# A first expert tile of one image computed while the other image is routed, on one Trainium2 core

## What was changed

A first tile of 3 blocks (384 places) of expert 0 takes tokens of the first image alone. Its places come from a small table of their own, built after the first half of routing, and its rows are gathered from the first image's stored half. Its two layers are issued among the matmuls of the second half's routing. The rank counter of expert 0 starts at -384 and is raised to 0 after the first image if it is below, so the general table holds what is left over from tile 1 on. The split of expert 0's weights moves into steps 9 to 15 of attention; the weights of expert 1 are loaded earlier and the second bias later. Logits and ranks of the first image are issued earlier. The scores of the chosen experts are normalised by GpSimd instead of VectorE. Buffers and PSUM banks are laid out anew. One `keep_busy(7)` becomes `keep_busy(14, 3)`, and most of those behind it fall away.

```diff
-TMAX = BLOCKS // 2
+TMAX = BLOCKS // 2 + 1
 WIDE = 3
 TILE = WIDE * P
 TILES = TMAX + 3
+EARLY = WIDE * P
+EARLY_COLS = WIDE + 1
+MID = (P - 1) / 2
...
-        O_STEP = [9, 10, 14, 15]
+        O_STEP = [9, 10, 13, 14]
+        SPLIT_STEP = {9: 0, 10: 1, 11: 2, 12: 3, 13: 4, 14: 5, 15: 6}
...
-            sp.wait_ge(pv_ready, GROUPS)
-            sp.dma_start(b2b[:, :], b2_d.partition_broadcast(P)).then_inc(bias_loaded, 16)
+            sp.wait_ge(pv_ready, GROUPS - 1)
+            load_expert(sp, 1)
...
+                pool.wait_ge(expd, half + 1)
+                pool.wait_ge(sel_ready, half + 1)
+                then(pool.tensor_tensor(total[:, 0:4, :], gate[:, :, 0:4].rearrange("p i e -> p e i"),
...
             for g in range(GROUPS):
                 inverse_std(g)
                 token_norm(g)
-            for half in range(2):
-                expert_scores(half)
-                row_hots(half)
+                if g == 1:
+                    expert_scores(0)
+            def gather_early():
+                pool.wait_ge(early_slots, 1)
+                pool.wait_ge(xs_stored, 16)
+                for i in range(WIDE):
+                    pool.indirect_dma_start(xg[:, i, :], None, xs_d[0:HALF * P, :],
+                                            bass.IndirectOffsetOnAxis(ap=early_in[:, i:i + 1], axis=0)
+                                            ).then_inc(early_gathered, 16)
+            gather_early()
+            row_hots(0)
+            expert_scores(1)
+            row_hots(1)
...
             keep_scores(0)
             move_scores(0)
             pool.wait_ge(xg_turned, 1)
+            pool.wait_ge(slots_ready, 1)
+            pool.wait_ge(xs_stored, 32)
             gather(1)
+            pool.wait_ge(bounds_ready, 2)
             pool.wait_ge(slots_ready, 2)
             pool.wait_ge(x1_stored, 16)
+            pool.wait_ge(y_added, 16)
...
+            tile(0, 0, 0, WIDE)
+            t0, odd0 = 1, 1
...
+                yield apart_of(0)
                 for i in range(1, ACT_HOTS[half]):
                     apart_of(i)
-                    hot_of(i - 1)
-                    if half == 0 and i == 5:
-                        gate_exp(1)
...
             for step in range(NBLK + 1):
+                if step == NBLK:
+                    xt_copy(0)
+                    xt_copy(1)
                 if step:
                     pt_high(step - 1, 0)
                     pt_high(step - 1, 1)
                 if step < NBLK:
                     exp_row(step)
-                if step - 1 in O_STEP[:3]:
+                if step in SPLIT_STEP:
+                    w_high(SPLIT_STEP[step])
+                if step - 1 in O_STEP:
                     squares(O_STEP.index(step - 1))
+                if step == NBLK:
+                    token_norm(1)
                 if step in (8, 12, 16):
                     ctx_high(step // 4 - 2)
                 if step == 12:
                     token_norm(0)
-                if step == 13:
-                    xt_copy(0)
-                    xt_copy(1)
-            squares(3)
-            squares(4)
-            ctx_high(3)
-            token_norm(1)
-            squares(5)
+            w_high(HJ - 1)
             xt_copy(2)
             xt_copy(3)
+            squares(4)
+            squares(5)
+            gate_exp(0)
+            ctx_high(3)
             token_norm(2)
             squares(6)
             squares(7)
-            gate_exp(0)
             xt_copy(4)
             xt_copy(5)
             token_norm(3)
+            hots = row_hots(0)
+            next(hots)
+            next(hots)
             xt_copy(6)
             xt_copy(7)
-            row_hots(0)
-            for k in range(3):
-                w_high(k)
-            row_hots(1)
+            for _ in range(4):
+                next(hots)
+            gate_exp(1)
+            act.activation(warm[:, :], eps_c[:, :], ACT.Gelu)
+            x_high(0)
+            for _ in hots:
+                pass
+            act.wait_ge(bias_loaded, 32)
+            gelu(0, 0, 0, TILE, 0)
+            gelu(0, 0, 1, TILE, 1)
+            hots = row_hots(1)
+            next(hots)
+            next(hots)
+            gelu(0, 0, 2, TILE, 2)
+            next(hots)
+            next(hots)
+            gelu(0, 0, 3, TILE, 0)
+            for _ in hots:
+                pass
+            gelu(0, 0, 4, TILE, 1)
             act.wait_ge(inv_ready, 2)
-            act.activation(slot_t[:, :], banks[:, INV_BANK, 0:P], ACT.Copy).then_inc(inv_taken, 1)
-            act.activation(warm[:, :], eps_c[:, :], ACT.Gelu)
-            for k in range(3, HJ):
-                w_high(k)
-            def x_high(n):
-                act.wait_ge(xg_turned, n + 1)
-                act.activation(x_hi[:, :, :], banks[:, 6:8, 0:TILE], ACT.Copy
-                               ).then_inc(xhi_done, 1)
+            act.activation(slot_t[:, :, :], banks[:, INV_BANK, 0:2 * P].rearrange("p (k n) -> p k n", k=2), ACT.Copy
+                           ).then_inc(inv_taken, 1)
+            for j in range(5, HJ):
+                gelu(0, 0, j, TILE, j % EARLY_RING)
...
+                if half == 0:
+                    then(dve.tensor_scalar(run[1][:, 0:1], run[1][:, 0:1], -MID, None, ALU.max))
...
+            def early_hots():
+                dve.wait_ge(rq_ready, 1)
+                dve.wait_ge(pv_ready, GROUPS)
+                then(dve.tensor_tensor(early_pos[:, :], posf[:, 0, :], posf[:, 1, :], ALU.min))
+                dve.tensor_tensor(early_block[:, :], qf[:, 0, :], qf[:, 1, :], ALU.min).then_inc(dve_step, 1)
+                steps[0] += 1
+                dve.wait_ge(dve_step, steps[0])
+                then(dve.scalar_tensor_tensor(early_row[:, :], early_block[:, :], float(-P), early_pos[:, :],
+                                              ALU.mult, ALU.add))
+                dve.tensor_tensor(early_r[:, :, :], iota_mid[:, :].unsqueeze(1).broadcast_to([P, HALF, P]),
+                                  early_row[:, :].unsqueeze(2).broadcast_to([P, HALF, P]), ALU.is_equal
+                                  ).then_inc(early_hot, 1)
+                four = [P, HALF, EARLY_COLS]
+                then(dve.tensor_tensor(early_one[:, :, :], early_name[:, :].unsqueeze(1).broadcast_to(four),
+                                       early_block[:, :].unsqueeze(2).broadcast_to(four), ALU.is_equal))
+                dve.tensor_tensor(early_q[:, :, :], early_one[:, :, :],
+                                  token_id[:, 0:HALF].unsqueeze(2).broadcast_to(four), ALU.mult
+                                  ).then_inc(early_hot, 1)
+            def early_rows():
+                dve.wait_ge(early_placed, 1)
+                table = banks[:, EARLY_BANK, 0:WIDE]
+                dve.tensor_scalar(early_in[:, :], table, -1.0, 0.0, ALU.add, ALU.max).then_inc(early_slots, 1)
+                then(dve.scalar_tensor_tensor(early_empty[:, :], table, 0.0, spare_row[:, 0, :],
+                                              ALU.is_equal, ALU.mult))
+                dve.scalar_tensor_tensor(early_out[:, :], table, -1.0, early_empty[:, :], ALU.add, ALU.add
+                                         ).then_inc(early_slots, 1)
+            def w_low(k):
+                c = slice(k * PIECE, (k + 1) * PIECE)
+                dve.wait_ge(whi_done, k + 1)
+                dve.tensor_tensor(w_lo[0][:, c], w_raw[0][:, c], w_hi[0][:, c].bitcast(F32),
+                                  ALU.subtract).then_inc(w_split, 1)
+            def x_low(n):
+                dve.wait_ge(xhi_done, n + 1)
+                dve.tensor_tensor(x_lo[:, :, :], banks[:, 6:8, 0:TILE], x_hi[:, :, :].bitcast(F32),
+                                  ALU.subtract).then_inc(x_split, 1)
+            def h_low(t, j, w):
+                dve.wait_ge(gelu_done, t * HJ + (j + 1 + RING))
+                dve.wait_ge(l2_done, t * HJ + (j + 1))
+                dve.tensor_tensor(h_lo[:, j, 0:w], h_raw[j % RING][:, 0:w], h_hi[:, j, 0:w].bitcast(F32),
+                                  ALU.subtract).then_inc(h_split, 1)
...
+                if step in SPLIT_STEP:
+                    w_low(SPLIT_STEP[step])
+            w_low(HJ - 1)
+            for n in (4, 5):
+                out_taken(n)
+                out_rows(n)
+            route_tops(0)
+            route_experts(0)
             context_low(3)
-            out_rows(5)
             for n in (6, 7):
                 out_taken(n)
                 out_rows(n)
-            for half in range(2):
-                route_gates(half)
-                route_ranks(half)
-                hots(half, (len(REST[0]), 2)[half])
-            meanwhile(dve.scalar_tensor_tensor(blocks_i[:, 0, :], run[2][:, :], float(P - 1), run[0][:, :],
+            route_ranks(0)
+            route_places(0)
+            early_hots()
+            column_hots(0, 0)
+            early_rows()
+            for n in range(len(REST[0])):
+                row_hot(0, n)
+            column_hots(0, 1)
```

(177 more changed lines are left out.)

256 lines of the change are left out of this document (114 added, 142 removed).

## The computation

```python
x = x + _L0_conv_ref(_ln_c(x), ...)          # 1x1 convs, softmax attention, 128 channels
t = _to_tokens(x)                            # (2, 1024, 256)
t = t + _L0_ffn_ref(_ln_t(t), Wg, W1, b1, W2, b2)

def _L0_ffn_ref(x, Wg, W1, b1, W2, b2):
    gate = jax.nn.softmax(xt @ Wg, axis=-1)
    topv, topi = jax.lax.top_k(gate, K)                          # K = 2 of E = 8
    topv = topv / (jnp.sum(topv, axis=-1, keepdims=True) + 1e-06)
    scores = jnp.zeros((T, E), dtype=xt.dtype).at[jnp.arange(T)[:, None], topi].set(topv)
    for e in range(E):
        h = jax.nn.gelu(xt @ W1[e] + b1[e], approximate=False)
        ye = h @ W2[e] + b2[e]
        out = out + ye * scores[:, e:e + 1]
```

## Baseline

| what | value |
|---|---|
| time, median of 3 runs | 394.83 us (394.52 to 395.97) |
| the profiled execution, span of its trace | 391.8 us |
| TensorE matmuls busy | 358.1 us, 91% |
| VectorE busy | 257.1 us, 66% |
| ScalarE busy | 253.7 us, 65% |
| GpSimd busy | 180.8 us, 46% |
| mean granted TensorE clock | 0.974 |

### Its profile

The page is one execution under the profiler, slowest core; times in us unless marked ns, Lnnn a source line. Parts: engine busy times, 40 slices in busy tenths (PEclk is TensorE's granted clock), DMA queues, the critical chain, the costliest instruction groups (busy, mean ns, idle before and its releaser), DMA issues.

```text
span 391.8 us, 8350 instructions
## 1 busy us (share of the span) xinstructions
PE 358.1 (91%) x2500; PEld 324.4 (83%) x2501; DVE 257.1 (66%) x650; ACT 253.7 (65%) x555; POOL 180.8 (46%) x233
## 2 busy tenths in 40 slices
PE   5989978999999988799999999999999999999950
PEld 4435456888788977799999999999999999999950
DVE  5859378688676899466539556894467764944530
ACT  1496557668666777486559656887568865875520
POOL 5800000002005555505776765777566547756562
PEclk9999999999999968999999999999999999999995
DMA  7810000000003377523833483375733734333342
GB/s 266 281 47 2 0 1 2 0 2 0 0 3 109 119 297 252 195 90 94 234 67 46 107 229 56 59 238 118 224 66 57 228 68 69 55 56 61 51 63 32
DMA packets 22966, 38.63 MB, mean 99 GB/s; under 512 B 2576, under 2 KB 17296, under 8 KB 22800
## 3 DMA queue, kind: packets, MB, share of 16 engines
q1 hardware_dynamic: 14896, 25.41, 19.1%
q0 software_dynamic: 8032, 12.82, 18.4%
HBM read 28.85 MB, written 9.37 MB: 98 GB/s over the span
## 4 chain that ended last, share of the span: by engine, by line
PE 74%; DVE 10%; ACT 5%; issue 4%; POOL 4%; DMA 1%; POOLq 0%; DVEq 0%; ACTq 0%
PE banks L1287 12%; PE banks L1289 12%; PE banks L1288 12%; PE banks L1627 9%; PE banks L1631 9%; PE banks L1629 8%; PE banks L1402 3%; PE banks L1325 3%; PE banks L1586 2%; ACT prob L683 2%; POOL xg L531 1%; DVE expx L924 1%; ACT pt_hi L692 1%; PE banks L1472 1%; DVE hot_q L1087 1%
## 5 line engine op out<-in xcount | busy, mean ns | idle before, releaser
L826 ACT ACTIVATE h_raw<-banks,b1t 128x256 f32<-128x256 f32 (+1 forms) x136 | 68.1, 501 | 64.4 <-PE banks L1289 64.4
L1233 DVE TENSOR_TENSOR h_lo<-h_raw,h_hi 128x256 fp32r<-128x256 f32 (+1 forms) x136 | 58.7, 439 | 65.8 <-ACT h_hi L829 64.6
L1627 PE MATMUL banks<-w_hi,h_hi 128*128 128x256 f32 x288 | 83.0, 288 | 0.5 <-DVE h_lo L1233 0.5
L1631 PE MATMUL banks<-w_hi,h_lo 128*128 128x256 f32 x288 | 81.4, 283 | 0.0
L1629 PE MATMUL banks<-w_lo,h_hi 128*128 128x256 f32 x288 | 81.4, 283 | 0.0
L579 POOL DMA_INDIRECT out_rows<-y_out,idx_out x36 | 65.8, 1827 | 32.5 <-DVE y_out L1224 22.3
L1287 PE MATMUL banks<-x_hi,w_hi 128*128 128x256 f32 (+1 forms) x272 | 79.0, 290 | 0.5 <-DVE x_lo L1263 0.5
L1289 PE MATMUL banks<-x_hi,w_lo 128*128 128x256 f32 (+1 forms) x272 | 78.6, 289 | 0.0
L1288 PE MATMUL banks<-x_lo,w_hi 128*128 128x256 f32 (+1 forms) x272 | 78.6, 289 | 0.0
L531 POOL DMA_INDIRECT xg<-xn_rows,idx_in x57 | 59.3, 1041 | 27.8 <-POOL idx_in L525 16.3
L829 ACT ACTIVATE h_hi<-banks,b1t 128x256 fp32r<-128x256 f32 (+1 forms) x136 | 68.1, 501 | 0.0
(11 more groups left out here) (220 smaller groups left out, 661.4 us busy)
## 6 DMA issues: line engine op xcount, KB each, us to landing
w_raw<-in_w SPq DMA_DIRECT2D x16, 1024.0 KB, 7.9
xn_rows<-xn SPq DMA_DIRECT2D x2, 1056.0 KB, 4.7
x<-in_x_tok SPq DMA_DIRECT2D x4, 512.0 KB, 6.2
out_rows<-x SPq DMA_DIRECT2D x1, 2048.0 KB, 9.3
b2b<-in_b SPq DMA_DIRECT2D x1, 1024.0 KB, 4.8
xg<-xn_rows,idx_in POOLq DMA_INDIRECT x57, 3.3
out_rows<-y_out,idx_out POOLq DMA_INDIRECT x36, 3.9
out_rows<-x POOLq DMA_DIRECT2D x1, 384.0 KB, 3.2
```

The source lines that it names most:

```text
L826: act.activation(h_raw[j % RING][:, 0:w], banks[:, j % RING, 0:w], ACT.Gelu, bias=bias)
L1233: dve.tensor_tensor(h_lo[:, j, 0:w], h_raw[j % RING][:, 0:w], h_hi[:, j, 0:w].bitcast(F32), ALU.subtract).then_inc(h_split, 1)
L1627: pe.matmul(out, h_hi[:, j, r], w_hi[e % 2][:, c], start=j == 0 and i < 2, stop=False, skip_group_check=width == WIDE)
L1631: ins = pe.matmul(out, h_lo[:, j, r], w_hi[e % 2][:, c], start=False, stop=j == HJ - 1, skip_group_check=width == WIDE)
```

## Measured

| kernel | median | all runs | mean granted clock |
|---|---|---|---|
| before | 394.84 us | 394.52 to 395.97 | 0.974 (profiled run) |
| changed | 409.52 us | 407.71, 409.17, 409.87, 414.15 | 0.938 to 0.955 |

A forecast was written before the change was run, and what follows sets the result against it. VectorE-heavy routing sets the time up to the first expert tile, TensorE bounds behind it; 19.0 us saved, less 9.8 for the later next tile and 1 for splits within attention, gains about 8: 386.5 us (381 to 392.5).

The forecast's parts named there:

- 19.0 us off behind routing: Behind routing, TensorE-bound: a well-filled early tile takes three of seven blocks of experts 0 and 1 away, saving 19.0 us.
- The hand-over to the second tile: Between the early tile and the next: output taken, rows turned and split, put at 3 us.
- the start of the next tile: First general tile behind routing: forecast to begin near 172 us instead of 162.2, costing 9.8 us.
- the early tile's first product: Start of the early tile during the second image's routing, forecast near 144 us.
- the first image's positions come 4 us ahead of 134.7: Routing of the first image: row positions, ready near 134.7 us before, estimated to be ready 4 us earlier.
- 7.9 us from the indices to the turned rows: Ahead of the early tile: index copy to first turned rows takes 7.9 us, as in the kernel before (152.67 to 160.62).
- 1.6 more to the first product: Ahead of the early tile: 1.6 us from the first turned rows to the tile's start, as in the kernel before.
- forecast as 28 us: Early tile's start to next tile's: 19.0 us own work, 3 routing matmuls, 3 queue waiting, 3 hand-over.
- 3 us for waiting in these queues: Within the early tile: 3 us of waiting in ScalarE's and VectorE's queues, which carry one-hots and GELUs together.
- where the forecast had 25: Early tile from first to last product: 19.0 us own work, 3 of routing's matmuls, 3 of queue waiting.
- The prediction's own way to the other side: Second image's routing delayed on full VectorE, early tile poorly filled: next tile near 178, about 398 us; slower had chance 0.09.

## Looking back

### Why the prediction was wrong

It forecast 386.5 us (381 to 392.5), faster; the changed kernel took 409.5 against 394.8.

**What held.** The forecast took 19.0 us off behind routing, one tile of three blocks of expert 0, without added blocks. The traces have 36 blocks before and after, and the general tiles take 211.3 us after and 229.6 before: 18.3 us. The hand-over to the second tile, forecast as 3 us, took 3.8 (192.9 to 196.75).

**The step that failed** is the start of the next tile. It was put near 172 us, 9.8 later than the first tile of before. It was at 196.75, 34.5 later, so 24.7 us later than forecast. With the saving of 18.3 that makes the loss of 16.2 us.

Of the 24.7 us, 16.2 had gone by the early tile's first product, put near 144 us and measured at 160.2. The forecast let the first image's positions come 4 us ahead of 134.7, for no reason that it gives; they came at 138.7. It took 7.9 us from the indices to the turned rows and 1.6 more to the first product from the kernel before, where TensorE had only fillers to do; with the other image's routing in the same queues it was 11.8 and 5.6. The other 8.5 us went between that product and the next tile, forecast as 28 us and measured as 36.5, where the early tile waited for a load.

Against the kernel before, the loss has these parts:

1. *The main cause of the loss, as its largest single part: the early tile waited for a load that it did not need yet.* `b2b` now lies in the memory of the turned tokens, so its load can only be issued behind the second image's logits; in SyncE's order it also stands behind the store that takes the second image's scores. It was issued at 161.1 us and took 8.4. The early tile's first GELU needs only the first bias, but both loads signalled one semaphore and ScalarE waited for both: 10.7 us of idle. Behind the GELU, in the queues of VectorE and ScalarE, stood the second image's one-hots, so the tile meant to fill routing's time held routing up. Splitting the semaphore, with the rest of the kernel unchanged, took the time to 399.4 and 400.7 us in two runs of four; the other two, at a lower granted clock, took 410.7 and 411.3. In two traces that differ in this alone the early tile's sum moved from 189.2 to 182.1 us and the span from 404.7 to 397.1: 7.6 us. The forecast had 3 us for waiting in these queues and never asked when the bias arrives, though the diff moves its load. The Trainium skill says in "Perfetto Trace Analysis", section "Tensor Engine Instruction (MATMUL, LD_WEIGHTS)", that ScalarE, VectorE and GpSimd work their queues strictly in order; the trace agrees, with 8.0 us of idle VectorE ahead of one-hots whose operands were ready.

2. *The start of the kernel, not in the forecast.* Four constant operations on VectorE ahead of the first normalisation cost 1.0 us, and attention began at 56.1 us instead of 52.9. Moving them behind attention gave a median of 406.5, 3.0 us less. Only the 1.0 is certain, since the clock of that stretch differs from execution to execution.

3. *The early tile starts late even without both.* With the two mended the kernel took 398.8 and 402.0 us in its two runs at the higher clock, still more than before, so the wait for the load explains why it lost so much but not why it lost: the next tile starts at 185.8, 23.6 us later than before, for 18.3 saved. That is the 5.3 us between its span of 397.1 and the 391.8 of before. The first image's positions came at 135.6 in that kernel, 26.4 us behind the start of attention's last row maximum where the kernel before had 26.6: nothing was gained, since VectorE still does the second image's rows ahead of them. The early tile's first product came at 157.4 us, not 144: from the early table at 137.9, TensorE's queue has fillers, all the second image's logits, turns and one-hots, at a granted clock of 0.62 from 142.9 to 157.4, and the gathered rows are turned behind them. This part is read from the chain; no experiment took it away. From there the tile took 24.6 us to its last product (157.4 to 182.0), where the forecast had 25: that part was sized right.

The three parts are 7.6, 3.4 (between the traces of the changed kernel and of the one with only the constants moved) and 5.3 us, together 16.3. They must add up to the difference of the two spans, as they are the steps between four traces, and each holds what the clock of its executions did.

**The prediction's own way to the other side**, a second image held up by the early tile's work, had the right direction with 178 us for the next tile and 398 us in all. Its reasons were wrong: the early tile was not poorly filled, and VectorE was not full. It is busy for 9.5 of 15.5 us there after the change, against 14.6 before. It waits for TensorE (7.1 us for the second image's logits) and for the bias.

**What stays open** is the price of the low clock. Three more kernels had both edits and one thing besides. Restoring the old order at the end of attention, with GpSimd's score normalisation moved later, gave 405.0 us and made the second image's logits only 0.75 us earlier; moving the score normalisation alone gave 401.7 and 404.6. In both, TensorE waited for the early table's operands, 3.0 and 3.3 us. Filler matmuls in TensorE's gaps kept the clock at 1.00 for 15 us and brought the first GELU only 1.8 us forward, with 403.7 us in all. None of the three paid.

### What to carry to other kernels

When work is moved ahead into a gap, list everything that it reads and ask of each when it arrives after the change; a semaphore shared by two loads makes the first user wait for the later one, and here that wait was 7.6 of the 16.3 us lost. Work put into the queues of a chain to fill it becomes part of the chain: a late operand of the filler holds up what stands behind it. A tile taken off the tail gains only what its start doesn't lose, so the start is to be walked through each engine's order, line by line, and not built from earlier starts that the queues don't give.

### What the runs showed of the hardware

The same kernel, alone on its core, can differ by 11 us from run to run, together with TensorE's granted clock. With only the bias' semaphore split, two runs took 399.4 and 400.7 us at a mean clock of 0.96, and two took 410.7 and 411.3 at 0.92; with the constants moved too, the four took 398.8, 402.0, 410.7 and 412.6. The kernel before, timed beside them, stayed within 392.9 to 397.1. Of the run of 410.7 us of the first, in windows of 10 us (the clock is the third value from the end):

```profile
120.00:130.00 10.00, 10.00 (x60) 9.24 (x58) 6.25 (x42) 3.95 (x13) 0.01 (x1) 0.73 0.32 108
...
150.00:160.00 10.00, 8.91 (x41) 8.11 (x40) 3.02 (x30) 6.34 (x14) 2.41 (x5) 0.50 0.00 0
160.00:170.00 10.00, 8.51 (x34) 8.49 (x35) 5.62 (x15) 5.38 (x14) 7.07 (x12) 0.56 0.50 163
170.00:180.00 10.00, 7.64 (x44) 6.81 (x42) 6.11 (x30) 6.48 (x16) 2.02 (x3) 0.79 0.13 52
180.00:190.00 10.00, 10.00 (x55) 10.00 (x55) 2.22 (x6) 2.50 (x5) 3.60 (x5) 0.70 0.20 46
```

From 120 to 130 us TensorE is never idle and the clock still falls to 0.50 (1.2 GHz), from 124 us on by windows of 2 us; 4.4 us of what it does there are the first image's 32 logit matmuls of 8 columns each, which the change put in one row. Of the six traces with this row, three fall there and three keep 1.00, that of the changed kernel among them, so the row alone does not decide it. The Trainium skill's "TensorE: Matmul & The Clock Gate", section "Part 1: The HAM clock gate", says that the slow clock is the default and recent activity releases it to 2.4 GHz. The falls behind TensorE's gaps of 2.1 us (the changed kernel) and 3.3 us (this one) near 138 us agree with that; the fall at 124 us shows that a busy share of 100% in the profile is no proof against it.
